# Macaron block with routed experts: router logits, shared expert and store order ahead of the experts, on one core

## The chip, the cores and the metric

One core of a Trainium2 chip runs the whole program. The metric is the device time of one execution in microseconds (us), lower is better.

## The reference, cut to what matters

```
x = x + 0.5 * ffn(layernorm(x))      # first routed layer, f1
x = x + attention(layernorm(x))      # 16 heads, X is (4, 512, 512)
x = x + 0.5 * ffn(layernorm(x))      # second routed layer, f2, same weights

def ffn(h):                          # E=64 experts, K=6, H=512, F=192, CAP=96
    logits = h @ gate_w                                  # (2048, 64)
    w, ids = grouped_topk(sigmoid(logits), bias)         # 4 of 8 groups, then 6 of 64
    y      = per expert, its first 96 tokens: silu(xb @ w_gate) * (xb @ w_up) @ w_down
    shared = silu(h @ ws_gate) * (h @ ws_up) @ ws_down   # inner width 192
    return scatter_add(y * w) + shared
```

All arithmetic of the layers is float32. There are 2048 tokens, in 16 tiles of 128.

## The kernel before, in words

Each engine has its instruction list written out by hand, and counting semaphores order the lists. The program runs five stages: the part before the experts of f1, the 64 experts of f1, attention, the part before the experts of f2 (its first 12 tiles and half of one shared up product lie inside the last attention steps), and the 64 experts of f2. The change touches the first and the fourth.

**Norm and transposition.** VectorE (DVE) takes moments of each tile (`dve_moments`, L784), a root with ScalarE (ACT) for each group (`dve_root`, `act_root`), and writes the normalised tile into one of four buffers XN (`dve_tile`, L800). Tile i waits there until the store of tile i-4 into the DRAM copy xn_d has landed (`s_xn`). TensorE (PE) transposes the tile (`pe_tile`, L265) and ACT copies it to xnT (`act_tile`, L581). In f1, group g+1 of moments and its root are issued ahead of the tiles of group g, on DVE and on ACT.

**Logits.** `pe_logits` (L273) multiplies per tile: the four blocks of xnT, 128 x 128, are stationary and the router's 64 columns move. It is issued one tile behind the transposition. The last one releases the sigmoid (`act_route`, L605). A float32 product counts as two instructions in the trace.

**Shared expert.** `pe_shared_up` (L285) computes for a group of 512 tokens gate and up as four blocks of 96 columns, four products of 512 columns each, into the banks of ps[1] and ps[3]. ACT takes the silu (L588), DVE multiplies (`dve_shared_mul`, L809), and the next up product waits for that. `pe_shared_down` (L299) makes for each of four tiles two products with 96 rows each; ACT evicts and stores them (L598, L600).

**Routing.** `dve_route` works through the masks (L834 to L881), the eight largest per tile (L887), the indices and the keys (L903); PE transposes the keys (L313). Then twelve rounds of maximum and replacement follow (L914, L917), numbered r = 0 to 11, with the denominator (L921) in round 5, then twelve short rounds (L940, L943), PE's transposition L325, and the token lists (L945, L947). The multiplications of the shared expert stand between these steps on DVE's list: in f1 multiplication 0 after L881, 1 after the keys, 2 at r = 6, 3 after the token lists; in f2 0 ahead of all, 1 after L881, 2 at r = 2, 3 at r = 11. On PE, f1 runs up 1, keys, down 0, up 2, down 1, up 3, L325, down 2, down 3; f2 runs up 1, up 2, keys, down 0, up 3, down 1, down 2, L325, down 3.

**Experts.** GpSimd (POOL) gathers the 96 tokens of an expert (L1133) once the lists exist, PE transposes (L340) and computes gate and up (L355 with 128 weight columns, L359 with 64), and for each pair the down products (L372 with 128 rows, L376 with 64). The weights lie in a ring of six pairs; SyncE (SP) loads pair q when pair q-6 is through.

**SP's list in f1.** X in four loads, the router, a wait for all of X, the shared weights (`load_shared`, L1253 to L1255), X to the accumulator in four stores of 1 MB (`keep`, L1247), and then the stores of the 16 XN tiles (`store_xn`, L1259), with the four loads of W_in behind tiles 1, 3, 5 and 7. The parts of W_in for attention are split by ACT (L752, between tiles 8 and 15) and POOL (L1219) and stored by `store_parts`, ahead of the expert weights 1 to 4.

## Time and profile before

| | us |
|---|---|
| median of 3 runs | 1521.2 (1514.78 to 1522.2) |
| the profiled execution | 1513.97 |
| its span in the trace | 1512.2 |
| PE busy | 1325.0 (88%) |
| DVE, ACT, POOL busy | 660.0, 548.6, 521.2 |
| part before the experts of f1 | 0 to 159.3 |
| from the last transposition of attention's output to the experts of f2 | 1072 to 1169.3 |

In the trace, times count from the start of the span. A row of the timeline merges neighbouring instructions of one kind; what stands in square brackets is the idle time of that engine before it and what ended it. PEclk is the clock granted to TensorE, 1.00 for 2.4 GHz and 0.50 for 1.2 GHz.

### The profile page before, as it was taken

Reading aid. Unit: us, or ns where it says so; the run is one execution under the profiler, and the core shown is the slowest. Engines: PE = TensorE matmul, PEld = TensorE weight load, DVE = VectorE, ACT = ScalarE, POOL = GpSimd, SP = SyncE. Lnnn points to the kernel's source line nnn. Section 1 sums busy time; section 2 is a strip of 40 time slices with the busy share of each in tenths; the row PEclk is TensorE's granted clock in tenths of the full one; section 3 lists DMA queues with packets and bytes.
Section 4 is the critical chain, followed back from the end, with each engine's and each line's share of the span. In section 5 each row is a group of like instructions: output and inputs, shape, how many; then the busy total and the mean of one; then the engine's idle time right before and its main releaser. Section 6 shows DMA issues by size and latency. Waiting matters only on the chain.

```text
span 1512.2 us, 21658 instructions
## 1 busy us (share of the span) xinstructions
PE 1325.0 (88%) x7858; PEld 817.9 (54%) x7858; DVE 660.0 (44%) x1356; ACT 548.6 (36%) x1264; POOL 521.2 (34%) x417
## 2 busy tenths in 40 slices
PE   2999999999992588999999899989887999999990
PEld 2733666666661444554564464445433776667660
DVE  4687122222224666555654754622586222222220
ACT  1411211111111178786876886853112111111110
POOL 0321255455542742232222322200021355545544
PEclk8799999999996787999999999969998999999995
DMA  8795699999997544222532342221736799999977
GB/s 314 279 333 172 202 317 307 322 306 312 309 272 234 193 130 120 71 77 67 136 101 70 98 113 70 71 70 49 275 122 192 236 311 309 313 308 310 312 195 126
DMA packets 142826, 307.09 MB, mean 203 GB/s; under 512 B 19584, under 2 KB 30208, under 8 KB 140416
## 3 DMA queue, kind: packets, MB, share of 16 engines
q1 hardware_dynamic: 109344, 238.07, 48.9%
q0 software_dynamic: 23808, 57.69, 17.0%
q10 hardware_dynamic: 9568, 9.94, 1.9%
q8 instruction: 64, 1.05, 0.3%
q14 instruction: 42, 0.34, 0.1%
HBM read 222.54 MB, written 61.87 MB: 188 GB/s over the span
## 4 chain that ended last, share of the span: by engine, by line
PE 59%; DMA 16%; DVE 10%; issue 4%; POOL 4%; ACT 4%; SPq 1%; ACTq 0%; DVEq 0%; POOLq 0%
DMA buf<-xn_d,tok 10%; PE ps L355 8%; PE ps L470 6%; PE ps L414 5%; PE ps L372 5%; PE ps L285 5%; PE ps L458 4%; PE ps L359 4%; PE ps L481 4%; PE ps L426 3%; PE ps L376 3%; PE ps L340 2%; PE ps L399 2%; PE ps L299 2%; PE ps L273 2%
## 5 line engine op out<-in xcount | busy, mean ns | idle before, releaser
L355 PE MATMUL ps<-bufT,gu 128*128 128x96 f32 x2048 | 251.4, 276 | 0.5 <-ACT bufT L631 0.5
L355 PEld LDWEIGHTS ps<-bufT,gu 128*128 128x128 f32 x2048 | 240.2, 193 | 2.4 <-issue 1.6
L1133 POOL DMA_INDIRECT buf<-xn_d,tok x128 | 127.7, 998 | 300.5 <-DVE osb L968 224.0
L1037 DVE TENSOR_REDUCE Mx<-ps 128x1 f32<-128x512 f32 x256 | 168.7, 684 | 106.9 <-PE ps L426 106.4
L961 DVE TENSOR_TENSOR h<-sg,ps 128x96 f32<-128x96 f32 x128 | 32.5, 254 | 399.2 <-ACT sg L637 263.8
L671 ACT ACTIVATE ps<-ps,Mx 128x512 f32<-128x512 f32 x256 | 171.4, 670 | 46.3 <-DVE Mx L1037 41.9
L697 ACT ACTIVATE PT<-ps 128x512 f32<-128x512 f32 x256 | 152.7, 603 | 69.5 <-PE ps L458 67.8
L637 ACT ACTIVATE sg<-ps 128x192 f32<-128x192 f32 x128 | 42.3, 330 | 329.7 <-PE ps L359 314.9
L458 PE MATMUL ps<-St 98*128 98x512 f32 x256 | 123.0, 491 | 6.4 <-ACT PT L697 5.9
L372 PE MATMUL ps<-wd,h 128*96 128x512 f32 x256 | 126.3, 616 | 2.3 <-DVE hr L962 2.3
L1175 POOL TENSOR_TENSOR t<-t,rp 128x512 f32<-128x512 f32 x32 | 41.1, 1284 | 248.7 <-DVE t L1022 245.3
L285 PE MATMUL ps<-xnT,wsgu 128*96 128x512 f32 x256 | 114.8, 607 | 12.7 <-DVE hTs L809 12.7
L968 DVE TENSOR_SCALAR osb<-ps,buf 96x512 f32<-96x512 f32 x128 | 89.9, 742 | 80.0 <-PE ps L376 80.0
L631 ACT COPY bufT<-ps 128x384 f32<-128x384 f32 x128 | 61.0, 478 | 169.7 <-PE ps L340 159.6
L426 PE MATMUL ps<-St 96*128 96x512 f32 x256 | 104.3, 428 | 15.7 <-DMA St<-HL 9.2
L359 PE MATMUL ps<-bufT,gu 128*64 128x96 f32 x2048 | 113.4, 253 | 0.0
L414 PE MATMUL ps<-xT,wqk 128*128 128x512 f32 x384 | 104.2, 409 | 4.3 <-DVE xT L1008 4.1
L470 PE MATMUL ps<-PT,V 128*32 128x512 f32 x512 | 104.6, 692 | 0.6 <-ACT PT L697 0.5
L359 PEld LDWEIGHTS ps<-bufT,gu 128*64 128x64 f32 x2048 | 89.2, 137 | 12.1 <-issue 0.2
L458 PEld LDWEIGHTS ps<-St 98*128 98x128 f32 x256 | 50.1, 200 | 82.8 <-issue 56.5
L340 PEld LDWEIGHTS ps<-cst,buf 96*128 96x128 f32 x512 | 46.8, 140 | 78.5 <-DMA buf<-xn_d,tok 50.4
L414 PEld LDWEIGHTS ps<-xT,wqk 128*128 128x128 f32 x384 | 74.3, 196 | 27.2 <-DVE HL L1028 6.0
(145 smaller groups left out, 1708.8 us busy)
## 6 DMA issues: line engine op xcount, KB each, us to landing
gu<-in_L_ffn_w_gate SPq DMA_DIRECT2D x64, 768.0 KB
gu<-in_L_ffn_w_up SPq DMA_DIRECT2D x64, 768.0 KB
wd<-in_L_ffn_w_down SPq DMA_DIRECT2D x64, 512.0 KB
St<-HL SPq DMA_DIRECT2D x192, 128.0 KB, 2.3
wr<-in_L_ffn_w_down SPq DMA_DIRECT2D x128, 128.0 KB
wqk<-wqk_d SPq DMA_DIRECT2D x16, 1024.0 KB, 5.2
xn_d<-XN SPq DMA_DIRECT2D x32, 256.0 KB, 2.3
X<-in_L_attn_X SPq DMA_DIRECT2D x4, 1024.0 KB, 10.9
```

The lines of the kernel that those rows point to most:

```text
L285: t = e.matmul(bank(2 + j if j < 2 else 4 + j)[0:FH, :], f.wsgu[:, c, j // 2, FH * (j % 2):FH * (j % 2) + FH], f.xnT[:, c, S * gq:S * gq + ...
L355: e.matmul(bk[:, CAP * j:CAP * j + CAP], w[:, c, 0:128], f.bufT[x % 3][:, c, :], start=(c == 0), stop=(c == 3))
L359: t = e.matmul(bk[o:o + 64, CAP:2 * CAP], w[:, c, 128:F], f.bufT[x % 3][:, c, :], start=(c == 0), stop=(c == 3), tile_position=(0, o), ski ...
L372: e.matmul(bank(4 + k)[0:CAP, :], f.h[(2 * q + k) % 4][:, :], wd[:, k, :], start=True, stop=False, skip_group_check=True)
L414: t = e.matmul(bk, wqk[u % 2][:, x, c, k, :], xT[y][:, c, :], start=(c == 0 and m == 0), stop=(c == 3 and m == 2))
L426: e.matmul(bank((4, 5, 7)[n % 3]), d[0:96, 0, hl, 128 * qt:128 * qt + 128], d[0:96, 1, hl, :], start=True, stop=True).then_inc(a_sc, 1)
L458: e.matmul(bank(2 + j % 2), d[0:98, 1, hl, 128 * kt:128 * kt + 128], d[0:98, 0, hl, :], start=True, stop=True).then_inc(a_ST, 1)
L470: t = e.matmul(bank(6)[32 * hl:32 * hl + 32, :], V[b % 2][:, kt, DH * h:DH * h + DH], PT[n % NP][:, :], start=(kt == 0), stop=(kt == 3), t ...
L671: e.activation(bk, bk, ACT.Exp, bias=Mx[:, qt, hl:hl + 1], accum_out=Dn[:, qt, hl:hl + 1]).then_inc(a_den, 1)
L697: e.activation(PT[n % NP][:, :], bank(2 + j % 2), ACT.Exp).then_inc(a_exp, 1)
L1037: e.tensor_reduce(Mx[:, qt, hl:hl + 1], bank((4, 5, 7)[n % 3]), AX, ALU.max, negate=True).then_inc(a_max, 1)
L1133: e.indirect_dma_start(out=f.buf[x % NB][:, :], out_offset=None, in_=f.xn_d, in_offset=bass.IndirectOffsetOnAxis(ap=f.tok[:, x:x + 1], axi ...
```

## The change

In f1, SP stores the normalised tiles first: `load_shared` comes behind tile 3, the W_in loads behind tiles 5, 7, 9 and 11, and `keep` behind the loads of expert pairs 1 to 3. The router's weights become stationary and 512 tokens move: one product group for four tiles, its result copied by ACT to lgT and turned back by four transpositions (`pe_turn_logits`) two tiles later. The shared expert's inner width is cut as 128 + 64: gate and up have a block of 128 columns each, and their blocks of 64 stand side by side in the array; down has one product with 128 rows and one with 64. The multiplication becomes two operations. ACT's split of W_in moves behind the sigmoid. PE's and DVE's orders change as shown. `pe_tiles` and `act_tiles` take the place of `pe_tile` and `act_tile` at all their calls; in attention the call of `pe_shared_up` for f2 is cut into part 0 (inside the last step) and part 1 (after it).

```
+        def pe_logits(e, f, g):
+            e.wait_ge(f_xT, 16 * f.n + 4 * g + 4)
...
+            bk = turn(e, (f.n, "lg", g), f_lgc, 4 * f.n + g + 1)
             for c in range(4):
+                t = e.matmul(bk[0:E, :], f.gw[:, c, :], f.xnT[:, c, S * g:S * g + S], start=(c == 0), stop=(c == 3))
+            t.then_inc(f_lgm, 1)
+        def pe_turn_logits(e, f, g):
+            e.wait_ge(f_lgc, 4 * f.n + g + 1)
+            for i in range(4 * g, 4 * g + 4):
+                t = e.transpose(bank(4 + i // 8)[...], f.lgT[g % 2][...], cst[0:E, C_ID:C_ID + E])
+            t.then_inc(f_lg, 1)
+        def pe_tiles(e, f, i):
+            pe_tile(e, f, i)
+            if i % 4 == 3:
+                pe_logits(e, f, i // 4)
+            if i % 4 == 1 and i > 4:
+                pe_turn_logits(e, f, i // 4 - 1)
+        def pe_shared_up(e, f, gq, parts=(0, 1)):
...
+            if 0 in parts:
                 for c in range(4):
+                    e.matmul(bank(2), gate[:, c, 0:128], x[:, c, :], start=(c == 0), stop=(c == 3))
+                for c in range(4):
+                    for w, o in ((gate, 0), (up, 64)):
+                        e.matmul(bank(3)[o:o + 64, :], w[:, c, 128:F], x[:, c, :], start=(c == 0), stop=(c == 3),
+                                 tile_position=(0, o), skip_group_check=True)
+            if 1 in parts:
+                for c in range(4):
+                    t = e.matmul(bank(6), up[:, c, 0:128], x[:, c, :], start=(c == 0), stop=(c == 3))
                 t.then_inc(f_up, 1)
         def pe_shared_down(e, f, gq):
...
-                for h in range(2):
-                    t = e.matmul(bank(i % 2), f.hTs[gq % 2][:, h, 128 * j:128 * j + 128], f.wsd[0:FH, h, :],
-                                 start=(h == 0), stop=(h == 1))
-                t.then_inc(f_dn, 1)
+                e.matmul(bank(i % 2), f.hTs[gq % 2][:, 0, 128 * j:128 * j + 128], f.wsd[:, 0, :], start=True, stop=False)
+                e.matmul(bank(i % 2), f.hTs[gq % 2][0:64, 1, 128 * j:128 * j + 128], f.wsd[0:64, 1, :], start=False, stop=True).then_inc(f_dn, 1)
         def pe_route(e, f):
+            pe_shared_up(e, f, 1)
             if f.n:
-                pe_shared_up(e, f, 1)
                 pe_shared_up(e, f, 2)
...
             pe_shared_down(e, f, 0)
-            if f.n:
-                pe_shared_up(e, f, 3)
-                pe_shared_down(e, f, 1)
-                pe_shared_down(e, f, 2)
-            else:
+            if not f.n:
                 pe_shared_up(e, f, 2)
-                pe_shared_down(e, f, 1)
-                pe_shared_up(e, f, 3)
+            pe_shared_down(e, f, 1)
+            pe_shared_up(e, f, 3)
+            pe_shared_down(e, f, 2)
+            pe_shared_down(e, f, 3)
             e.wait_ge(f_fst, 23 * f.n + 23)
             e.transpose(bank(4)[0:CAP, 0:E], f.first[:, :], cst[0:E, C_ID:C_ID + E]).then_inc(f_fT, 1)
-            if not f.n:
-                pe_shared_down(e, f, 2)
-            pe_shared_down(e, f, 3)
+        def act_tiles(e, f, i):
+            act_tile(e, f, i)
+            if i % 4 == 3:
+                g = i // 4
+                e.wait_ge(f_lgm, 4 * f.n + g + 1)
...
+                e.copy(f.lgT[g % 2][:, :], bank(has[f.n, "lg", g])[0:E, :]).then_inc(f_lgc, 1)
         def act_route(e, f):
...
+            if not f.n:
+                for c in range(4):
+                    e.wait_ge(s_wf[c], 16)
+                    e.copy(wh[c][:, :], wf[c][:, :].bitcast(F32)).then_inc(w_hi, 1)
             act_shared_silu(e, f, 0)
         def dve_shared_mul(e, f, gq):
...
-            e.tensor_tensor(f.hTs[gq % 2][:, :, :], f.sgs[:, :, :], ps[3][0:FH, :, :], ALU.mult).then_inc(f_hs, 1)
+            e.tensor_tensor(f.hTs[gq % 2][:, 0, :], f.sgs[:, 0, :], bank(6), ALU.mult)
+            e.tensor_tensor(f.hTs[gq % 2][0:64, 1, :], f.sgs[0:64, 1, :], bank(3)[64:128, :], ALU.mult).then_inc(f_hs, 1)
         def dve_route(e, f):
             e.tensor_reduce(rank, grp(P1), AX, ALU.add).then_inc(f_step, 1)
+            if not f.n:
+                dve_shared_mul(e, f, 0)
...
-            dve_shared_mul(e, f, f.n)
+            if f.n:
+                dve_shared_mul(e, f, 1)
...
-                if r == 2 and f.n:
+                if r == (2 if f.n else 3):
                     dve_shared_mul(e, f, 2)
-                if r == 6 and not f.n:
-                    dve_shared_mul(e, f, 2)
-                if r == 11 and f.n:
+                if r == (6 if f.n else 8):
                     dve_shared_mul(e, f, 3)
...
-            if not f.n:
-                dve_shared_mul(e, f, 3)
         def sp(e):
             load_router(e, f1)
-            for g in range(4):
-                e.wait_ge(s_x[g], 16)
-            load_shared(e, f1)
-            for g in range(4):
-                keep(e, f1, g)
             for i in range(NT):
                 store_xn(e, f1, i)
-                if i in (1, 3, 5, 7):
-                    c = i // 2
+                if i == 3:
+                    load_shared(e, f1)
+                if i in (5, 7, 9, 11):
+                    c = i // 2 - 2
...
             for q in range(1, 4):
                 load(e, f1, q)
+            for g in range(4):
+                e.wait_ge(s_x[g], 16)
+                keep(e, f1, g)
             e.wait_ge(s_y, 64)
```

The rest of the diff is names, shapes of the buffers, and the calls that follow from these.

## Rows read from the trace of the kernel before

**Rows 1.** Windows: us, busy time (x) of PE, PEld, DVE, ACT, POOL, PEclk, DMA share, GB/s

```profile
150.00:570.00 420.00, 359.89 (x2782) 251.24 (x2781) 139.93 (x314) 95.39 (x235) 199.07 (x161) 0.93 0.88 263
1200.00:1480.00 280.00, 265.26 (x2284) 189.13 (x2280) 71.03 (x174) 44.73 (x113) 140.06 (x114) 0.98 1.01 290
```

**Rows 2.** Timeline of the start, DVE: the normalised tiles 0 to 3, then 4 and 5

```profile
16.16 2.70 DVE L800 TENSOR_SCALAR XN<-X,MV,sm 128x512 f32<-128x512 f32 x4
35.55 1.41 DVE L800 TENSOR_SCALAR XN<-X,MV,sm 128x512 f32<-128x512 f32 x2 [9.81 <-DMA xn_d<-XN]
```

**Rows 3.** Timeline of PE, transpositions and logits, at either clock

```profile
53.10 1.81 PE L273 MATMUL ps<-gw,xnT 128*128 128x64 f32 x8
61.69 0.61 PE L265 MATMUL ps<-cst,XN 128*128 128x128 f32 x4
62.13 1.00 PE L273 MATMUL ps<-gw,xnT 128*128 128x64 f32 x8
```

**Rows 4.** Windows of the start, PE alone: us, PE busy (x), PEclk, DMA share, GB/s

```profile
28.50:30.00 1.50, 0.00 (x0) 0.50 1.05 411
54.00:55.50 1.50, 1.50 (x9) 0.50 0.16 60
```

**Rows 5.** Timeline of f1's sigmoid, shared expert and keys, by ACT, PE and DVE

```profile
64.57 1.02 ACT L605 ACTIVATE R<-ps 128x1024 f32<-128x1024 f32 x1
64.25 13.93 PE L285 MATMUL ps<-xnT,wsgu 128*96 128x512 f32 x32
81.64 15.67 PE L285 MATMUL ps<-xnT,wsgu 128*96 128x512 f32 x32 [3.46 <-DVE hTs L809]
77.46 1.22 DVE L875 TENSOR_REDUCE R<-R 128x128 f32<-128x1024 f32 x1
93.34 1.23 DVE L903 SCALAR_TENSOR_TENSOR R<-R,R 128x1024 f32<-128x1024 f32 x1
98.02 7.03 PE L299 MATMUL ps<-wsd,hTs 96*128 96x512 f32 x16
99.54 1.22 DVE L914 MAX8 lst<-ps 128x8 f32<-128x1024 f32 x1
102.12 1.23 DVE L914 MAX8 lst<-keyT 128x8 f32<-128x1024 f32 x1
132.60 0.20 DVE L934 COPY cand<-lst 64x96 f32<-64x96 f32 x1
142.63 0.26 PE L325 MATMUL ps<-cst,first 64*96 64x64 f32 x1 [3.24 <-DVE first L940]
```

**Rows 6.** Timeline, then the tile view of buf: the first gather, its landing, the first expert

```profile
144.35 1.24 POOL L1133 DMA_INDIRECT buf<-xn_d,tok  x1 [25.74 <-DVE tok L947]
159.29 0.85 PE L340 MATMUL ps<-cst,buf 96*128 96x96 f32 x8 [0.78 <-ACT XN L598]
DMA to landing us min/median/max: 4.9/4.9/4.9
```

**Rows 7.** Timeline of PE in narrow windows: a change of product form at the first down pair

```profile
170.67 0.59 PE L372 MATMUL ps<-wd,h 128*96 128x512 f32 x1
171.19 0.67 PE L376 MATMUL ps<-wr,hr 64*96 64x512 f32 x2
171.70 0.60 PE L376 MATMUL ps<-wr,hr 64*96 64x512 f32 x2
```

**Rows 8.** Timeline around f2's routing, by PE, ACT, DVE and POOL

```profile
1078.00 1.02 ACT L605 ACTIVATE R<-ps 128x1024 f32<-128x1024 f32 x1
1158.48 0.34 PE L325 MATMUL ps<-cst,first 64*96 64x64 f32 x1 [6.60 <-DVE first L940]
1158.75 9.72 PE L299 MATMUL ps<-wsd,hTs 96*128 96x512 f32 x16
1161.53 1.09 POOL L1133 DMA_INDIRECT buf<-xn_d,tok  x1 [26.18 <-issue]
1169.25 0.85 PE L340 MATMUL ps<-cst,buf 96*128 96x96 f32 x8 [0.78 <-ACT XN L598]
```

More of the change, by code:

```diff
@@ L174, in macaron_kernel @@
         s_all = sem("s_all")
-        f_bs, f_mv, f_ve, f_sq, f_rs, f_xn, f_tr, f_xT, f_lg = [sem("f_" + x) for x in (
-            "bs", "mv", "ve", "sq", "rs", "xn", "tr", "xT", "lg")]
+        f_bs, f_mv, f_ve, f_sq, f_rs, f_xn, f_tr, f_xT, f_lgm, f_lgc, f_lg = [sem("f_" + x) for x in (
+            "bs", "mv", "ve", "sq", "rs", "xn", "tr", "xT", "lgm", "lgc", "lg")]
         f_up, f_si, f_hs, f_dn, f_shc = [sem("f_" + x) for x in ("up", "si", "hs", "dn", "shc")]
@@ L213, in __init__ @@
                 f.keyT = at("keyT", A2 + 32 * KB, [128, T // 2])
-                f.sgs = at("sgs", A2 + 36 * KB, [FH, 2, S])
-                f.hTs = [at("hTs", A2 + 40 * KB, [FH, 2, S]), at("hTs", A2 + 4 * KB, [FH, 2, S])]
+                f.lgT = [at("lgT", A2 + 2 * KB * j, [E, S]) for j in range(2)]
+                f.sgs = at("sgs", A2 + 36 * KB, [128, 2, S])
+                f.hTs = [at("hTs", A2 + 40 * KB, [128, 2, S]), at("hTs", A2 + 4 * KB, [128, 2, S])]
                 A3 = A2 + 44 * KB
@@ L282, in pe_shared_up @@
             e.wait_ge(f_xT, 16 * f.n + 4 * gq + 4)
-            for j in js:
+            if 0 in parts:
                 for c in range(4):
-                    t = e.matmul(bank(2 + j if j < 2 else 4 + j)[0:FH, :], f.wsgu[:, c, j // 2, FH * (j % 2):FH * (j % 2) + FH],
-                                 f.xnT[:, c, S * gq:S * gq + S], start=(c == 0), stop=(c == 3))
-            if js[-1] == 3:
+                    e.matmul(bank(2), gate[:, c, 0:128], x[:, c, :], start=(c == 0), stop=(c == 3))
[3 more added lines that the diff above has]
+                                 tile_position=(0, o), skip_group_check=True)
@@ L559, in pe @@
             pe_attention(e)
[L560 removed]
+            pe_shared_up(e, f2, 0, (1,))
             for i in range(12, NT):
[L562 to L565 removed]
+                pe_tiles(e, f2, i)
+            pe_turn_logits(e, f2, 3)
             pe_route(e, f2)
@@ L587, in act_shared_silu @@
                 e.wait_ge(f_hs, 4 * f.n + gq)
-            e.activation(f.sgs[:, :, :], ps[1][0:FH, :, :], ACT.Silu).then_inc(f_si, 1)
+            e.activation(f.sgs[:, :, :], ps[1][:, :, :], ACT.Silu).then_inc(f_si, 1)
         def act_shared_down(e, f, gq):
@@ L747, in act @@
                     if i >= 0:
-                        act_tile(e, f1, i)
-                        if i in (8, 10, 12, 14):
-                            c = i // 2 - 4
-                            e.wait_ge(s_wf[c], 16)
-                            e.copy(wh[c][:, :], wf[c][:, :].bitcast(F32)).then_inc(w_hi, 1)
+                        act_tiles(e, f1, i)
             act_route(e, f1)
@@ L875, in dve_route @@
             e.tensor_reduce(rank, grp(P1), AX, ALU.add).then_inc(f_step, 1)
+            if not f.n:
+                dve_shared_mul(e, f, 0)
             e.wait_ge(f_step, 21 * f.n + 11)
@@ L948, in dve_route @@
                                    op0=ALU.add, op1=ALU.subtract).then_inc(f_tokd, 1)
-            if not f.n:
-                dve_shared_mul(e, f, 3)
         def dve_experts(e, f):
```

61 lines of the change are left out of this document (22 added, 39 removed).

## The prediction

> **What bounds the kernel now.** I read the windows first. The stretch of experts is full of transfers: DMA share 0.88 over 420 us that hold f1's experts and the turn to attention, 1.01 over 280 us of f2's, while PE is also nearly always busy [rows 1]. The change leaves the experts' work alone, and a full ring of twelve experts' weights stands ready before they start, so I take a stage of experts as a block of fixed length: what the stage before it gains or loses passes on one to one. What counts is two moments, the first expert of f1 (159.29 us, [rows 6]) and of f2 (1169.25, [rows 8]).
>
> In f1 the timeline of DVE shows where the start is lost: tiles 0 to 3 are normalised by 18.9 us, tile 4 only at 35.55, after 9.81 us in which DVE waited for the store of tile 0 to land [rows 2]; that store stood on SP's queue behind the wait for X, the shared weights and 4 MB of `keep`. From there PE paces, with transpositions and logits at its lower level: eight logits instructions take 1.81 us, later 1.00 [rows 3], and the granted clock is 0.50 with PE idle at 28.5 us and still 0.50 with PE without a gap at 54 us [rows 4]. The sigmoid comes at 64.57. From it to the first expert are 94.7 us [rows 5, 6], in which PE and DVE pass the lead to and fro: DVE's route to L875, up 1, the keys, the twelve rounds, the token lists.
>
> In f2 the same stretch is 1078.00 to 1169.25, 91.25 us, and L325 comes 80.5 us after the sigmoid [rows 8].
>
> **Durations that I use.** A float32 instruction of 512 columns is 0.43 us apart from the next (13.93 / 32, and 7.03 / 16, [rows 5]), at half the clock 0.86. A transposed tile is 0.44 us of PE time (0.61 with the last one's end, [rows 3]), twice that at the lower level. A round is 2.58 us (102.12 - 99.54), the list's end from L934 to L325 is 10.0, DVE from the sigmoid's start to the end of L875 is 14.1, and from there to the end of the keys 15.9, of which one multiplication is 1.1: 14.8 without it, 1.8 up to L881 and 13.0 from there [rows 5].
>
> **Products.** An up product was 32 instructions, 13.8 us. Now it is 8 + 8 of 128 columns and 16 of 64 columns that stand in pairs: like [rows 7], where two instructions of L376 start together at 171.19 and two at 171.70. So 24 slots, 10.3 us, **3.4 less** each. A down product keeps 16 instructions, 6.9 us. But its forms now alternate, 128 rows, 64 rows, 128 rows. In [rows 7] the L372 before L376 starts at 170.67 and L376 at 171.19, 0.09 above the pace, and the next start is at 171.70, 0.08 above it: 0.17 us for a change of form. The Trainium skill, TensorEngine Tiling, Key Properties, says that changing the tiling mode drains TensorE. By that rule the new down products pay at every change; without it they cost what they did. What is not shown is whether a product with 64 rows that stands at position 0 changes the form at all. Bounds: nothing, and 8 changes x 0.17 = 1.4 us for each group. I take 1.4, since the nearest row has the same 64 rows; down becomes 8.2 us, and up with its two changes 10.65.
>
> **Logits.** Before, a tile took 8 instructions in 0.84 us, the group of four 3.4; now a group takes 8 instructions of 512 columns, 3.4, and four short transpositions (0.4) and an ACT copy (0.5) more. No gain in work. Its price is that ACT waits at tile 3, 7, 11, 15 for the whole group, and the next root stands behind that on ACT.
>
> **Start of f1.** Store 0 goes out at 17 us and has 11 us to land before anyone wants it. Tile 3 is turned and copied by 21.0, group 0's product follows (6.8 us at the lower level; up 1 below shows 512-column products bringing the clock back, so I take 5.4), copy at 27.0, root 2 and its five DVE steps to 28.4: tile 4 is **7 us** earlier than 35.55. Tiles 4 to 7, turn, product 1 and its copy: 36.3; root 3, tile 8 at 37.7; tiles 8 to 11 and product 2 to 45.0; tiles 14 and 15 wait for stores 10 and 11, which share the queues with two W_in loads (46.5); product 3 ends about 52.4, copy and turn: sigmoid at about 54.5, **10 us earlier**. Bounds: 11 earlier if nothing waits; with all four products at the lower level the same sum gives 70, 5.5 later. ACT's four splits move behind the sigmoid, where ACT has nothing to do until up 0 ends, 10 us later: free, and without that cover silu 0 would wait for them. POOL's halves of them end before POOL is wanted for the route. The split parts' stores, `keep` and the loads of pairs 1 to 4 come later on SP's queue than now, but PE wants pair 1 only after the first expert, over 60 us on: free too.
>
> **f1 from the sigmoid** (times from it). DVE: 14.1, then multiplication 0 in two operations, 1.3 (as L903's 1.23 for 1024 columns, and a second start): 15.4. PE has ended up 0 at 10.1 and idles over 5 us, so up 1 pays what it pays now (15.67 against 13.93 after 3.46 idle, 1.7): ends 28. DVE has the keys at 15.4 + 14.8 = 30.2; keys turned 31.2 (before 33.6). Four rounds on, at 41.9, DVE comes to multiplication 2, but PE has down 0 to 39.4 and up 2 to 50.1, silu 51.1: DVE **stands still 9 us**. Multiplied at 52.4; down 1 ends 58.3, up 3 68.9, silu 70.0. Rounds 4 to 8 and the denominator end 66.9, wait for it: 71.3. Three rounds, 6.4, and 10.0: L325 at 87.7, against 78.1 now. Now the experts follow 16.6 us after L325, since down 2 and 3 lie there; after the change they lie before it, and the gather does: 6.6 us from L325 to landed (144.35 + 4.9 - 142.63, [rows 6]). 94.4 against 94.7: **no change**.
>
> **Start of the experts.** PE idles now for some 10 us around L325, so the clock falls. After such a gap down 3 took 9.72 us in f2 against 6.9 [rows 8], 2.8 lost; the experts' products of 96 columns bring it back as well, I assume: **+2.5** in f1 and +2.5 in f2 (there the 2.8 of down 3 is in the 91.25 already). Bounds: 0, and 13 (below).
>
> **f2.** In attention's last steps twelve tiles' logits become three products, equal; two turns and ACT's waits in front of the exponentials: **+1.5** (bounds -1, +3). After attention half an up product less (-3.4) but a whole product, copy and turn behind the last tile instead of 0.5 (+3.8, and three tiles' logits less, while the normalised tiles come no sooner): about **0**. From the sigmoid: multiplication 0 at 4.8, up 1 to 17.1 with its 1.7, multiplication 1 at 20.8 (DVE's route), up 2 with 1.7 again to 33.1, keys 33.9, turned 34.8. Multiplication 2 at 44.4 (down 0 ends 43.0); down 1 now goes ahead of up 3: 51.2, 61.9, silu 62.9. DVE reaches r = 6 at 56.3 and waits 6.6 us; before, multiplication 3 stood at r = 11. Done 64.2, five rounds 11.6, 10.0: L325 at 85.8, **5.3 later** than now. Then 7.9 to landed (1161.53 + 4.9 - 1158.48): 93.7 against 91.25, **+2.4**.
>
> **Sum.** -10 + 0 + 2.5 in f1, +1.5 + 0 + 2.4 + 2.5 in f2: -1.1 us. The profiled execution took 1513.97, which lies 7 below the median of 1521.2 (a spread as large as any effect here), so I put it at 1519 against that median. About 0.5%, 7.6 us, is what a measurement can tell from none.
>
> **Rivals.** *Faster:* products with 64 rows at position 0 change no form. Then two downs ahead of multiplication 3 are 2.7 us shorter in each layer, -5.4, and with the clock back at once at the experts another -2 to -3: 1511. For: the rows show the charge only where two row positions alternate. Against: nothing else in the kernel has 64 rows. *Slower, the clock at the first experts:* the stream of 128-column weight loads and 96-column products is close in shape to the router's 64-column products, which ran without a gap at 0.50 [rows 4]. If it stays there until the first down pair, the three experts ahead of it double (they took 10 us, from 159.29 to the first L372, three instructions before 170.67) and the pair's own 2.9 too: 13 us instead of 2.5, in both layers, +21: 1540. It decides once the low stretch is over some 9 us. Against: f2's experts follow a gap now, but with down 3 between. *Slower, at the start:* the new logits, 64 of 128 array columns, do not raise the clock: sigmoid at 70, 15.5 more than forecast: 1534.
>
> **Chances.** Forecast 0.42 (own range 1512 to 1526), faster rival 0.32, the two slower 0.13 each. The range reaches down to 1504 for both ends of the unknown terms together (all free, -5.4 - 5 - 2.5 and the start's last 1), and up to 1534. Faster 0.32, same 0.42, slower 0.26.
>
> **What would show it.** In the changed profile: tile 4 near 28 us and the first sigmoid near 54; logits at 0.43 us an instruction from product 1 on; DVE idle some 9 us before multiplication 2 of f1 and 6 before multiplication 3 of f2; L325 87 us behind its sigmoid in both; down products of 8.2 us, up of 10.7; a granted clock of 0.50 for a few us at each first expert. It is wrong if DVE does not wait in the rounds (then 5 to 9 us are won), if down stays at 6.9, or if a stage of experts changes its length.

## The result: 1542.2 us, 1.2% slower

| | median us | lowest to highest | runs | ratio to before, 95% interval |
|---|---|---|---|---|
| before | 1521.7 | 1514.8 to 1527.6 | 4 | |
| changed | 1542.2 | 1532.5 to 1543.8 | 4 | 1.0123 (1.0063 to 1.0183) |

The forecast was 1519 with a range of 1504 to 1534. The kernel became 20 us slower, the side that had a chance of 0.26, and it lies 8 us outside the range. The profiled execution of the changed kernel took 1542.1 us (span 1540.3), its own median; that of before lay 7 us below its median, so the two profiles differ by 28.1 us where the medians differ by 20.5. Every kernel below was run beside the kernel before in the same set of runs, whose medians for before are 1517.6 to 1520.4 us, so across sets the ratios are the better comparison. A run over 1.5% above the fastest of its kernel counts as slow and is left out; that concerns two of the ten runs of one kernel, the one with the stores first, a down product moved and the new logits.

The first line of the changed kernel's page (before: see the table above the prediction):

```profile
span 1540.3 us, 21364 instructions
```

The same windows as [rows 1], moved by some 20 us in f2 (columns: us, busy time of PE, PEld, DVE, ACT and POOL, PEclk, DMA share, GB/s):

```profile
150.00:570.00 420.00, 347.88 (x2720) 249.04 (x2719) 135.35 (x315) 79.70 (x197) 198.68 (x162) 0.91 0.88 258
1220.00:1500.00 280.00, 266.36 (x2337) 190.84 (x2335) 70.14 (x174) 46.17 (x116) 140.73 (x115) 1.00 1.03 297
```

The DMA share in the stages of experts is what it was. A stage-by-stage table of the two profiles shows where they differ (us; every number is the difference of two starts in a timeline):

| stage | before | changed |
|---|---|---|
| start to f1's sigmoid | 64.6 | 54.1 |
| f1's sigmoid to the first expert's transposition | 94.7 | 105.2 |
| first expert to the first down pair, f1 | 10.0 | 13.3 |
| f1's down pairs, first to last | 290.3 | 297.6 |
| attention, to its last output product | 581.4 | 592.9 |
| from there to f2's sigmoid | 13.3 | 13.6 |
| f2's sigmoid to the first expert | 91.2 | 92.1 |
| first expert to the first down pair, f2 | 10.0 | 13.9 |
| f2's down pairs | 294.6 | 295.9 |

The start was won as forecast (54.06 against 54.5), and by the first expert it is gone. The two largest rows behind it, attention with 11.5 us and f1's down pairs with 7.3, are in code that nobody edited; the section on the prediction comes back to them. These rows are picked from the timelines of ACT, POOL, DVE and PE in the changed kernel, from its first tiles to that expert:

```profile
26.22 2.73 DVE L812 TENSOR_SCALAR XN<-X,MV,sm 128x512 f32<-128x512 f32 x4
20.89 3.65 PE L276 MATMUL ps<-xnT,gw 128*64 128x512 f32 x8 [0.68 <-ACT xnT L588]
54.06 1.02 ACT L621 ACTIVATE R<-ps 128x1024 f32<-128x1024 f32 x1
54.98 5.58 ACT L625 CAST wh<-wf 128x1536 fp32r<-128x1536 f32 x4
56.52 14.89 POOL L1231 TENSOR_TENSOR wf<-wf,wh 128x1536 fp32r<-128x1536 f32 x4 [56.08 <-ACT wh L625]
56.44 0.69 DVE L855 TENSOR_TENSOR R<-R 128x512 f32<-128x512 f32 x1
57.05 3.97 DVE L856 TENSOR_TENSOR R<-R 128x512 f32<-128x512 f32 x1
61.06 3.53 DVE L858 TENSOR_TENSOR R<-R 128x256 f32<-128x256 f32 x1
...
68.07 3.63 DVE L860 TENSOR_TENSOR R<-R 128x256 f32<-128x256 f32 x1
71.73 0.42 DVE L862 TENSOR_TENSOR R<-R 128x256 f32<-128x256 f32 x1
81.06 5.42 PE L303 MATMUL ps<-xnT,wsgu 128*128 128x512 f32 x8 [16.96 <-DVE hTs L822]
86.42 3.65 PE L306 MATMUL ps<-xnT,wsgu 128*64 128x512 f32 x16
98.77 1.12 PE L322 MATMUL ps<-wsd,hTs 128*128 128x512 f32 x2
99.82 1.12 PE L323 MATMUL ps<-wsd,hTs 64*128 64x512 f32 x2
117.10 0.69 DVE L821 TENSOR_TENSOR hTs<-sgs,ps 128x512 f32<-128x512 f32 x1 [9.56 <-ACT sgs L604]
153.96 0.26 PE L343 MATMUL ps<-cst,first 64*96 64x64 f32 x1 [2.20 <-DVE first L954]
159.23 0.90 PE L355 MATMUL ps<-cst,buf 96*128 96x96 f32 x4 [5.01 <-DMA buf<-xn_d,tok]
```

Read the four DVE operations from 57.05 to 71.73 (L856 and L858 to L860, of which L859 is left out). L862 behind them, with 256 columns, takes 0.42 us; L858 to L860, of the same form and size, take 3.53 to 3.63. They are not longer work: in exactly this stretch POOL runs its four subtractions of the split of W_in (L1231, 14.89 us, 3.7 each), which the change moved behind the sigmoid. DVE gets through one operation for each of POOL's. ACT's four copies (L625), which moved too, end at 60.56, and L860 is as slow at 68.07 as L858 at 61.06, so it is not they. PE then has nothing for 16.96 us before up 1, against 3.46 in [rows 5].

### The profile page after: what moved, and what is told of

Its sections match the earlier page's. It is cut to its first block, busy times and chain, and to the rows that moved or that the text cites. A ratio compares the mean times of both kernels' runs of the same rounds, so it can differ in the third digit from the quotient of the medians.

```text
span 1540.3 us, 21364 instructions
## 1 busy us (share of the span) xinstructions
PE 1314.8 (85%) x7698; PEld 782.0 (51%) x7698; DVE 669.5 (43%) x1364; ACT 553.3 (36%) x1272; POOL 522.6 (34%) x417
## 4 chain that ended last, share of the span: by engine, by line
PE 59%; DMA 15%; DVE 11%; issue 5%; ACT 4%; POOL 4%; SPq 0%; ACTq 0%; DVEq 0%; POOLq 0%
PE ps L370 9%; DMA buf<-xn_d,tok 9%; PE ps L429 5%; PE ps L485 5%; PE ps L387 5%; PE ps L473 4%; PE ps L374 4%; PE ps L496 4%; PE ps L441 3%; PE ps L391 3%; PE ps L355 3%; PE ps L414 2%; PE ps L303 1%; ACT ps L687 1%; DMA xn_d<-XN 1%
## 5 line engine op out<-in xcount | busy, mean ns | idle before, releaser
L370 PE MATMUL ps<-bufT,gu 128*128 128x96 f32 x2048 | 255.0, 279 | 9.0 <-issue 8.1
L370 PEld LDWEIGHTS ps<-bufT,gu 128*128 128x128 f32 x2048 | 243.6, 195 | 11.8 <-issue 10.7
L713 ACT ACTIVATE PT<-ps 128x512 f32<-128x512 f32 x256 | 152.9, 604 | 63.7 <-PE ps L473 61.9
L429 PE MATMUL ps<-xT,wqk 128*128 128x512 f32 x384 | 107.1, 418 | 5.3 <-DVE xT L1020 5.0
L355 PE MATMUL ps<-cst,buf 96*128 96x96 f32 x512 | 72.1, 265 | 29.0 <-DMA buf<-xn_d,tok 27.3
L374 PEld LDWEIGHTS ps<-bufT,gu 128*64 128x64 f32 x2048 | 90.3, 138 | 12.2 <-issue 0.5
L473 PEld LDWEIGHTS ps<-St 98*128 98x128 f32 x256 | 50.8, 203 | 89.0 <-issue 63.5
L355 PEld LDWEIGHTS ps<-cst,buf 96*128 96x128 f32 x512 | 48.1, 144 | 87.9 <-DMA buf<-xn_d,tok 62.6
```

What stands on the lines that cost most here:

```text
L355: t = e.transpose(bank(x % 2)[:, CAP * c:CAP * c + CAP], f.buf[x % NB][:, 128 * c:128 * c + 128], cst[0:CAP, C_ID:C_ID + CAP])
L370: e.matmul(bk[:, CAP * j:CAP * j + CAP], w[:, c, 0:128], f.bufT[x % 3][:, c, :], start=(c == 0), stop=(c == 3))
L374: t = e.matmul(bk[o:o + 64, CAP:2 * CAP], w[:, c, 128:F], f.bufT[x % 3][:, c, :], start=(c == 0), stop=(c == 3), tile_position=(0, o), ski ...
L429: t = e.matmul(bk, wqk[u % 2][:, x, c, k, :], xT[y][:, c, :], start=(c == 0 and m == 0), stop=(c == 3 and m == 2))
L473: e.matmul(bank(2 + j % 2), d[0:98, 1, hl, 128 * kt:128 * kt + 128], d[0:98, 0, hl, :], start=True, stop=True).then_inc(a_ST, 1)
L713: e.activation(PT[n % NP][:, :], bank(2 + j % 2), ACT.Exp).then_inc(a_exp, 1)
```

## The experiments

**Was it POOL that held DVE?** The theory: DVE's operations whose inputs both lie in SBUF cannot start while POOL runs one that reads SBUF. The rival: the new cut of the shared expert and the orders cost it. From both sides: the split alone moved back, and the split alone moved into the kernel before. A third run repeats the changed kernel. The first edit (act_route loses the four copies in turn; the second kernel is that of before with the opposite edit):

```diff
                         act_tiles(e, f1, i)
+                        if i in (8, 10, 12, 14):
+                            c = i // 2 - 4
+                            e.wait_ge(s_wf[c], 16)
+                            e.copy(wh[c][:, :], wf[c][:, :].bitcast(F32)).then_inc(w_hi, 1)
```

> The changed kernel, with ACT's split copies back behind tiles 8, 10, 12 and 14. Theory A (POOL's subtractions hold DVE up: five DVE operations of the route took 3.5 to 4.0 us beside them instead of 0.4 to 0.7, 13 us in all): L856 to L860 go back to under 1 us each, L325's counterpart comes 10 to 13 us earlier, the first expert of f1 near 148 to 150 us, the total some 11 us less than the changed kernel. The sigmoid may come up to 4 us later, since POOL now meets DVE at tiles 12 to 15. Rival B (the operations are slow by themselves or by the transfers beside them): the five stay at 3.5 us and the first expert near 159.

Measured: 1529.8 us (10 runs), ratio 1.0081 (1.0043 to 1.0118); from f1's sigmoid to the first expert 92.4 us instead of 105.2. The sigmoid itself came at 61.9 us.

> The kernel before, with only ACT's split copies moved behind the sigmoid of f1. Theory A: four DVE operations of the route stretch to 3.5 us each; DVE leads there, up 1 comes 10 to 13 us later, the first expert of f1 at 169 to 172 us instead of 159.3, total 10 to 13 us more than before. If the late split were free, as the prediction had it: within 2 us of before.

Measured: 1527.1 us (10 runs), ratio 1.0052 (1.0017 to 1.0086); the same stretch 107.1 us instead of 94.7. In this stretch the two edits give -12.8 and +12.4 us. The medians moved by less: the second kernel lies 9.5 us above before, the first 7.5 us below the repeat of the changed kernel in the same set. The timeline of the changed kernel with the split back, at the same lines of DVE:

```profile
64.93 0.68 DVE L856 TENSOR_TENSOR R<-R 128x512 f32<-128x512 f32 x1
65.65 0.42 DVE L858 TENSOR_TENSOR R<-R 128x256 f32<-128x256 f32 x1
66.78 0.43 DVE L862 TENSOR_TENSOR R<-R 128x256 f32<-128x256 f32 x1
```

and that of before with the split moved late:

```profile
64.26 14.88 POOL L1219 TENSOR_TENSOR wf<-wf,wh 128x1536 fp32r<-128x1536 f32 x4 [63.82 <-ACT wh L609]
64.79 3.95 DVE L843 TENSOR_TENSOR R<-R 128x512 f32<-128x512 f32 x1
68.77 3.53 DVE L845 TENSOR_TENSOR R<-R 128x256 f32<-128x256 f32 x1
```

Without POOL the step from L856 to L862 is 1.85 us (64.93 to 66.78), with it 14.68 (57.05 to 71.73): 12.8 us, the whole of what the edit moves. The Trainium skill, SBUF — State Buffer, Who interferes with whom, says that a VectorE instruction with two SBUF inputs contends with a GpSimd instruction that reads SBUF, and that the shared ports are an exclusive lock. These rows agree: 0.42 us of work takes 3.5, nearly one subtraction of POOL.

With the split back, 12 us over the before of its set (1517.6) stay even so. The changed kernel was repeated:

> The changed kernel once more, unaltered, for a second profile. The stretches that the change does not touch took longer in its profile than before: the experts of f1 from first to last down product 297.6 us against 290.3, from the last scatter issue of f1 to the last product of attention 611.6 against 600.2. If that is the scatter of executions, a second profile differs from the first in them by several us, up or down; if the change causes it, it shows the same 7 and 11 us again.

Measured: 1537.3 us (4 runs), ratio 1.0128 (1.0055 to 1.0200), the same loss as the first time. The two long stages that nobody edited are long again, 296.8 us in f1's down pairs and 590.6 in attention. One stage differed: its first sigmoid came at 61.3 us instead of 54.1. Two of its four new logits products ran at the lower clock, 6.1 us instead of 3.65; one of them:

```profile
32.48 6.08 PE L276 MATMUL ps<-xnT,gw 128*64 128x512 f32 x8 [0.68 <-ACT xnT L588]
```

**Do the new orders cost the rest?** On top of the split, PE's, ACT's and DVE's orders in the route were set back, so that down 2 and 3 of f1 again stand behind L325.

```diff
             e.transpose(bank(4)[0:CAP, 0:E], f.first[:, :], cst[0:E, C_ID:C_ID + E]).then_inc(f_fT, 1)
+            if not f.n:
+                pe_shared_down(e, f, 2)
+            pe_shared_down(e, f, 3)
...
-                if r == (6 if f.n else 8):
+                if r == 11 and f.n:
                     dve_shared_mul(e, f, 3)
```

> The changed kernel with the split back and the orders of PE, ACT and DVE from the sigmoid on as before, so that of the change only the stores, the logits and the 128 + 64 columns stay. Theory A with the order as a second loss: DVE does not wait 9.6 us before multiplication 2 and 3.4 before 3 of f1; first expert of f1 near 150 or earlier, the stretch from f2's sigmoid to its first expert 3 to 5 us shorter than the 92 of the changed kernel; total 1505 to 1515. If the orders cost nothing: as the kernel with the split back alone.

Measured: 1545.6 us (4 runs), ratio 1.0214 (1.0132 to 1.0296). Not faster but the slowest of all. What is left in it of the change are the stores, the logits and the cut in 128 + 64. Its PE timeline around the gap before L347 (which is L325 of before):

```profile
141.73 0.34 PE L347 MATMUL ps<-cst,first 64*96 64x64 f32 x1 [5.51 <-DVE first L964]
142.00 2.07 PE L322 MATMUL ps<-wsd,hTs 128*128 128x512 f32 x2
...
172.05 2.07 PE L323 MATMUL ps<-wsd,hTs 64*128 64x512 f32 x2
174.90 1.51 PE L362 MATMUL ps<-cst,buf 96*128 96x96 f32 x8 [0.78 <-ACT XN L621]
```

and two PE windows there (columns: us, PE busy, PEclk, DMA share, GB/s):

```profile
145.00:150.00 5.00, 5.00 (x6) 0.50 0.64 191
165.00:170.00 5.00, 5.00 (x6) 0.50 0.14 52
```

Down 2 and 3, 16 products, ran from 142.0 to 174.9 at a granted clock of 0.50 with PE never idle: 32.9 us for work of 16.9 at full clock. The clock fell in the gap of 5.5 us and did not come back as long as products with 128 and with 64 rows alternated. That the alternation holds it down is one theory; the rival is that the gap alone, or the place, does it.

**Does the alternation hold the clock down?** The same kernel, only that the second product of each tile also has 128 rows. Rows 64 to 127 of its weights are a second copy of rows 0 to 63, and its operand comes from one multiplication of all 128 rows. For the last 64 inner columns this kernel leaves out silu(gate) times up: gate and up are each multiplied by their own silu, so the shared expert's result is not the reference's. The rest is computed as before.

```diff
-                e.matmul(bank(i % 2), f.hTs[gq % 2][0:64, 1, 128 * j:128 * j + 128], f.wsd[0:64, 1, :], start=False, stop=True).then_inc(f_dn, 1)
+                e.matmul(bank(i % 2), f.hTs[gq % 2][:, 1, 128 * j:128 * j + 128], f.wsd[:, 1, :], start=False, stop=True).then_inc(f_dn, 1)
...
-            e.tensor_tensor(f.hTs[gq % 2][0:64, 1, :], f.sgs[0:64, 1, :], bank(3)[64:128, :], ALU.mult).then_inc(f_hs, 1)
+            e.tensor_tensor(f.hTs[gq % 2][:, 1, :], f.sgs[:, 1, :], bank(3), ALU.mult).then_inc(f_hs, 1)
...
+            e.dma_start(f.wsd[64:128, 1, :], ws_down[128:F, :]).then_inc(s_fw, 16)
```

> The kernel with the split and the orders back, with one more edit: the second down product takes 128 rows instead of 64 (the upper 64 hold data that don't belong there, so the shared expert's sum is not the reference's; everything else is computed). Theory C (alternating products of 128 and 64 rows drain at each change, 0.2 us, and do not bring the clock back once it has fallen): down products stand 0.43 us an instruction apart, 6.9 us a group instead of 8.4; behind L325's counterpart of f1, where the 32 down instructions took 33 us without a break at 0.50, they take 15 to 18; first expert of f1 15 us earlier, total about 20 us less than that kernel. Rival: the low clock there comes from something else, and the stretch stays at 27 us or more.

Measured: 1518.8 us (10 runs), ratio 1.0000 (0.9977 to 1.0024); 27 us faster than with the alternation, with the same number of PE instructions. PE's timeline:

```profile
138.27 0.34 PE L347 MATMUL ps<-cst,first 64*96 64x64 f32 x1 [8.36 <-DVE first L964]
138.54 2.07 PE L322 MATMUL ps<-wsd,hTs 128*128 128x512 f32 x2
...
142.11 1.40 PE L322 MATMUL ps<-wsd,hTs 128*128 128x512 f32 x2
...
155.45 0.85 PE L362 MATMUL ps<-cst,buf 96*128 96x96 f32 x8 [0.78 <-ACT XN L621]
```

The gap before it is even longer (8.36 us), and after 4 us the clock is back: 16.9 us from 138.5 to the expert, not 32.9. Nor is the start of the experts slow (10.0 us to the first down pair, against 13.7). In f2 the same shows: from its sigmoid to the first expert 88.5 us, against 95.7. So the products with 64 rows between those with 128, not the gap, keep the clock low. It is not the mean number of rows either: the kernel before has 96 rows in every product, the same mean, and its down 3 came back from 0.50 within 9.72 us after a gap of 6.60 [rows 8]. Whether the change of form or the 64 rows by themselves do it is not shown, since no run has products with 64 rows alone.

**The parts alone, on the kernel before.** The cut in 128 + 64 alone:

```diff
-                for h in range(2):
-                    t = e.matmul(bank(i % 2), f.hTs[gq % 2][:, h, 128 * j:128 * j + 128], f.wsd[0:FH, h, :],
-                                 start=(h == 0), stop=(h == 1))
-                t.then_inc(f_dn, 1)
+                e.matmul(bank(i % 2), f.hTs[gq % 2][:, 0, 128 * j:128 * j + 128], f.wsd[:, 0, :], start=True, stop=False)
+                e.matmul(bank(i % 2), f.hTs[gq % 2][0:64, 1, 128 * j:128 * j + 128], f.wsd[0:64, 1, :], start=False, stop=True).then_inc(f_dn, 1)
```

(with its up products, multiplication and loads as in the change).

> The kernel before with the shared expert's cut alone: 128 + 64 columns up, 128 + 64 rows down, in before's order. Up products 10.9 us instead of 13.8, down 8.4 instead of 6.9. If the clock is no matter: the first expert of f1 within 3 us of before (up is shorter, two downs behind the lists are 3 longer), f2's the same, total within 4 us of before. Theory C: one or both groups of down products behind a gap stay at 0.50 throughout, 8 to 16 us each, total 1525 to 1545.

Measured: 1540.1 us (4 runs), ratio 1.0132 (1.0104 to 1.0160). From f1's sigmoid to the first expert it takes 108.2 us (before 94.7), in f2 95.6 (91.2), and the experts' starts 12.5 and 13.5 us (10.0 and 10.0): 24 us together, of which the shorter up product gives 2.7 back after attention (10.6 against 13.3). The median's loss is 22. Its PE timeline shows the same long low stretch, 138.05 to 170.95:

```profile
138.05 2.07 PE L305 MATMUL ps<-wsd,hTs 128*128 128x512 f32 x2
...
170.95 1.51 PE L345 MATMUL ps<-cst,buf 96*128 96x96 f32 x8 [0.78 <-ACT XN L603]
```

The stores first alone, in SP's order of the change:

```diff
             load_router(e, f1)
-            for g in range(4):
-                e.wait_ge(s_x[g], 16)
-            load_shared(e, f1)
-            for g in range(4):
-                keep(e, f1, g)
             for i in range(NT):
                 store_xn(e, f1, i)
-                if i in (1, 3, 5, 7):
-                    c = i // 2
+                if i == 3:
+                    load_shared(e, f1)
+                if i in (5, 7, 9, 11):
+                    c = i // 2 - 2
...
+            for g in range(4):
+                e.wait_ge(s_x[g], 16)
+                keep(e, f1, g)
             e.wait_ge(s_y, 64)
```

> The kernel before with SP's order alone changed: tiles stored first, shared weights behind tile 3, W_in behind tiles 5 to 11, keep behind expert pairs 1 to 3. The forecast's reading of the start (tile 4 waits 9.8 us for its store) says: tile 4 near 26 us, sigmoid 8 to 10 us earlier, near 55 to 57, and total 1508 to 1512. If PE's pace at the lower clock holds the tiles anyway: sigmoid above 60 and total within 4 us of before.

Measured: 1509.9 us (9 runs), ratio 0.9930 (0.9902 to 0.9957). The sigmoid comes at 52.5 us, 12 earlier than before and earlier than in the changed kernel, with the old logits. The stretch behind it gives nothing back (92.2 us against 94.7), so the first expert starts 14.6 us earlier, but the median is only 8.3 us lower; in the profile f1's down pairs take 5.8 us longer (296.1 against 290.3) and f2's 1.4. DVE's timeline at its start:

```profile
26.03 2.70 DVE L800 TENSOR_SCALAR XN<-X,MV,sm 128x512 f32<-128x512 f32 x4
38.81 8.47 DVE L800 TENSOR_SCALAR XN<-X,MV,sm 128x512 f32<-128x512 f32 x4 [1.39 <-DMA xn_d<-XN]
```

The second row shows POOL's hold once more: four of these normalisations take 8.47 us where the first four take 2.70, since the split lies beside them, but here it costs less than the stores' order wins.

**Stores first and one down product moved.** On top of the former, in f1 multiplication 3 goes into the second rounds and down 2 ahead of L325, so that one down stands before that gap and one behind.

```diff
+                pe_shared_down(e, f, 2)
             e.wait_ge(f_fst, 23 * f.n + 23)
             e.transpose(bank(4)[0:CAP, 0:E], f.first[:, :], cst[0:E, C_ID:C_ID + E]).then_inc(f_fT, 1)
-            if not f.n:
-                pe_shared_down(e, f, 2)
             pe_shared_down(e, f, 3)
```

> The kernel with the stores first, and in f1 multiplication 3 inside the second rounds and down 2 ahead of L325 instead of behind it, so that down 3 alone covers the first gather. From the rows of before: down 2 ends 146.2 where the lists end 142.6, L325 3.6 later, down 3 6.9: the first expert 5 to 6 us earlier than with the stores alone. Total 1503 to 1508. Rival: the clock falls in a gap somewhere and takes it back.

Measured: 1496.7 us (4 runs), ratio 0.9857 (0.9823 to 0.9892). PE meets no gap before the transposition (L326), and a group of down takes 7.03 to 7.13 us:

```profile
128.58 7.03 PE L299 MATMUL ps<-wsd,hTs 96*128 96x512 f32 x16
135.55 0.26 PE L326 MATMUL ps<-cst,first 64*96 64x64 f32 x1
135.73 7.13 PE L299 MATMUL ps<-wsd,hTs 96*128 96x512 f32 x16
143.65 0.96 PE L339 MATMUL ps<-cst,buf 96*128 96x96 f32 x8 [0.78 <-ACT XN L597]
```

The expected 1503 to 1508 was missed on the fast side, and not by the stretch that was edited: the first expert starts at 143.65 us, only 1.0 earlier than with the stores alone (144.68), where 5 to 6 were expected. It was run again, in another set:

> The kernel with the stores first and down 2 ahead of L325 once more, unaltered. Its 4 runs gave 1496.7, the kernel that only holds f2's down 2 back gave 1508.9 over 10 runs with the same length of f2's route, and the two profiles differ by 10.6 us in attention's body, which neither edits. If that body scatters from one set of runs to another, this repetition lies between 1497 and 1509, clearly below before all the same; if the hold itself cost the 12 us, it gives 1497 again.

Measured: 1502.4 us (6 runs), ratio 0.9887 (0.9850 to 0.9924). Two sets of one kernel differ by 6 us; the win over before is 1.1 to 1.4%. The stores alone give 0.7%, and this kernel 0.4 to 0.7% more. Here the first expert starts at 139.83, 4.9 us earlier than with the stores alone, about what the moved down was expected to give. The two profiles differ in up 1 behind its gap, first this kernel's first profile, then its second:

```profile
71.00 15.67 PE L285 MATMUL ps<-xnT,wsgu 128*96 128x512 f32 x32 [4.48 <-DVE hTs L808]
68.88 13.97 PE L285 MATMUL ps<-xnT,wsgu 128*96 128x512 f32 x32 [2.62 <-DVE hTs L808]
```

So the rival, a gap elsewhere that takes it back, came in the first profile. That this profile is the shorter one all the same (span 1492.0 against 1498.3) comes from stages that the edit does not touch (attention 576.8 us against 582.6, the shortest of all profiles), and is luck as far as the record shows.

**Does the rest of the change add to this kernel?** The new logits on top of it:

```diff
-        def pe_logits(e, f, i):
+        def pe_logits(e, f, g):
...
+                t = e.matmul(bk[0:E, :], f.gw[:, c, :], f.xnT[:, c, S * g:S * g + S], start=(c == 0), stop=(c == 3))
```

> The kernel with stores first and down 2 ahead, with one edit more: the changed kernel's logits (router's weights stationary). They take no less of PE and add copies, turns and ACT's waits; four products of 512 columns in the start may bring the clock back. By the four profiles with these logits the first sigmoid falls between 54 and 68 us, against 52.5 and 52.9 with the old ones and the stores first: so 2 to 10 us later at the start, 1 in attention's last steps, total 1499 to 1508 against 1497. If they pay: 1495 or less.

Measured: 1519.4 us (8 runs, 1507 to 1529), ratio 0.9998 (0.9958 to 1.0037): the win is gone. The sigmoid comes at 63.5 us, against 52.9 and 52.6 in the two profiles without them. Three of the four products run mostly at the lower clock (5.2 to 5.6 us); two of them:

```profile
21.70 5.43 PE L276 MATMUL ps<-xnT,gw 128*64 128x512 f32 x8 [0.67 <-ACT xnT L589]
45.34 5.56 PE L276 MATMUL ps<-xnT,gw 128*64 128x512 f32 x8 [1.33 <-ACT xnT L589]
```

Over all profiles the sigmoid stands at 52.5 to 53.8 us in the four kernels with stores first and the old logits, and at 54.1 to 68.0 in the seven with stores first and the new ones. The first number of this second group was the one that the forecast met, and that was luck.

**The orders of the change without its cut.** Split and cut set back; stores, logits and the new orders stay.

```diff
-            gate, up, x = f.wsgu[:, 0, :, :], f.wsgu[:, 1, :, :], f.xnT[:, :, S * gq:S * gq + S]
+            for j in js:
...
-            e.tensor_tensor(f.hTs[gq % 2][:, 0, :], f.sgs[:, 0, :], bank(6), ALU.mult)
-            e.tensor_tensor(f.hTs[gq % 2][0:64, 1, :], f.sgs[0:64, 1, :], bank(3)[64:128, :], ALU.mult).then_inc(f_hs, 1)
+            e.tensor_tensor(f.hTs[gq % 2][:, :, :], f.sgs[:, :, :], ps[3][0:FH, :, :], ALU.mult).then_inc(f_hs, 1)
```

> The changed kernel with ACT's split and the shared expert's 96-wide cut as before; the stores, the logits and the new orders stay. Adding up the parts: up products 2.9 us longer, so DVE waits longer before multiplications 2 and 3, first expert of f1 3 to 6 us behind its sigmoid's 92.4 of the kernel with the split back alone, f2's the same 3 to 6; down 1.5 us shorter each takes half of that back. Total 1528 to 1538 if the orders then cost what the waits say; if the cut was what hurt also in this order, 1520 or less.

Measured: 1541.0 us (4 runs), ratio 1.0159 (1.0106 to 1.0212). That is 3 us above the expected range. It differs from the kernel of the last paragraph by the orders alone, and is 21.6 us slower. Four stretches hold most of that: from the sigmoid to the first expert 97.2 against 88.4 us in f1 and 95.6 against 93.4 in f2, and from the first expert to the first down pair 13.6 and 13.9 against 10.0 and 10.0, 18.6 us together (the two profiles differ by 12.1, since other stages came out shorter). PE's timeline before f1's experts:

```profile
138.97 13.90 PE L316 MATMUL ps<-wsd,hTs 96*128 96x512 f32 x32
157.81 0.34 PE L338 MATMUL ps<-cst,first 64*96 64x64 f32 x1 [4.95 <-DVE first L948]
```

With all four downs ahead of the transposition, PE stands idle for 4.95 us before it and through the gather behind it; the first sixteen weight products of the experts, as the trace counts them, then take 3.62 us instead of 2.02. With the old cut the new orders only cost, measured against the best kernel's orders; against those of before no run has them alone.

**Can f2's gap be filled the same way?** In the best kernel f2's down 2 was held until the second rounds, to close the gap before its transposition.

```diff
                 pe_shared_down(e, f, 1)
+                e.wait_ge(f_cnd, 24 * f.n + 24)
                 pe_shared_down(e, f, 2)
```

> The same kernel (stores first, down 2 ahead, old logits) with down 2 of f2 held back until the second rounds begin, so that PE's gap lies ahead of it and not ahead of L325. Down 2 pays the low clock and ends about when the lists do, down 3 then runs at the full clock: 6.9 us instead of 9.7, and the first expert of f2 comes 2 to 3 us earlier after the sigmoid (90 instead of 92.5), or waits for the gather at 8 us behind L325. Total 1 to 3 us less, hardly to be told in the times. Rival: L325 comes later behind down 2, and nothing is won.

Measured: 1508.9 us (10 runs), ratio 0.9939 (0.9905 to 0.9973). A miss: the sigmoid of f2 to its first expert is 92.4 us, without the wait 92.5. PE's timeline there:

```profile
1142.99 7.13 PE L299 MATMUL ps<-wsd,hTs 96*128 96x512 f32 x16 [2.44 <-DVE cand L935]
1152.55 0.34 PE L327 MATMUL ps<-cst,first 64*96 64x64 f32 x1 [2.42 <-DVE first L940]
1152.82 10.09 PE L299 MATMUL ps<-wsd,hTs 96*128 96x512 f32 x16
```

The gap before the transposition is 2.42 us now instead of 5.1, and the clock still falls: down 3 takes 10.09 us, as it did without the wait (10.12) and nearly as in [rows 8]. The 12 us by which this run is above the first of the best kernel lie in stages that it did not edit (attention 587.4 us against 576.8); against the second set of the best kernel it is 6.5 above. That repeat (1502.4) lies between the two outcomes that its text names, so whether the wait costs anything in the total stays open; its own stretch shows nothing.

## Why the prediction was wrong

**The step that failed** is "ACT's four splits move behind the sigmoid, where ACT has nothing to do until up 0 ends, 10 us later: free", with "POOL's halves of them end before POOL is wanted for the route". It asked who else wants ACT and POOL, and not whom a busy POOL stops. The price is 12.8 us by the rows, 12.8 and 12.4 by the two edits. The trace of before has signs of it: beside a subtraction of POOL, DVE's normalisations take up to 2.9 us, otherwise 0.75. From the timelines of POOL and DVE in before:

```profile
55.38 3.43 POOL L1219 TENSOR_TENSOR wf<-wf,wh 128x1536 fp32r<-128x1536 f32 x1 [1.47 <-ACT wh L752]
56.48 2.86 DVE L800 TENSOR_SCALAR XN<-X,MV,sm 128x512 f32<-128x512 f32 x1 [1.41 <-issue]
```

With that term in the sum, 1519 would have become 1532, still inside the range; the 10 us from there to 1542 are not explained by this step. (The sum itself gives 1521.2 - 1.1 = 1520; the forecast of 1519 has a microsecond for which it gives no term.) The slower rival "the clock at the first experts" named 1540 and came close by its number alone: it needed 13 us more at each start of the experts, and 3.3 and 3.8 were measured. The rest of it, step by step:

- **Start.** Tile 4 at 26.2 us and the sigmoid at 54.06 (54.5 forecast) in one profile, 61.3 in the next. The mechanism of the stores was right. What was wrong is that the new logits were held to be worth nothing and to keep the clock: their products stayed low in some executions, which was the rival "slower, at the start" (70, 15.5 us); the seven profiles lie from the forecast, 54.1, up to 68.0, near that rival. Stores first with the old logits are both earlier and steadier.
- **f1 from the sigmoid.** L343 came 99.9 us behind the sigmoid, forecast 87.7; the difference of 12.2 is POOL's hold: with the split back it came 87.1 behind. The waits were right: 9.56 us before multiplication 2 (forecast 9), 9.27 with the split back. From L343 to the expert 5.3 us (6.6).
- **f2 from the sigmoid.** L343 85.6 us behind it (85.8), the wait before multiplication 3 7.17 us (6.6), the expert at 92.1 (93.7). Right.
- **Down and up.** A tile's two products take 2.11 us, a group 8.43 (8.2 forecast); without the changes of form it would be 6.87, so a change costs 0.20 us instead of 0.17. An up group takes 10.9 us (10.65). The Trainium skill, TensorEngine Tiling (Array Packing), Key Properties, has the drain at a change of tiling mode that the forecast weighed. The runs agree for a product with 64 rows at position 0: with 128 rows in both products a group at full clock takes 6.87 us (94.71 to 101.58 in that profile).
- **Start of the experts.** +3.3 and +3.8 us (2.5 each): the mechanism was right, the size low. The clock stays at 0.50 for the first 5 us and over, of windows of the changed kernel (PE alone):

```profile
159.00:164.00 5.00, 4.31 (x21) 0.50 0.62 175
164.00:169.00 5.00, 5.00 (x49) 0.75 0.16 45
```

- **Attention's tail.** Forecast +1.5; the last step took 49.6 us against 46.9, but the edited kernels with the old logits show 48.4 to 48.8 there and those with the new ones 48.1 to 49.9, so no cost as large can be told from scatter. After attention 13.6 against 13.3, forecast 0, and both of its terms show: 10.6 us with the new cut alone (forecast -3.4, measured -2.7) and 16.0 with the new logits alone (+3.8, measured +2.7).
- **Experts and attention as blocks of fixed length.** Not right in the profiled pair: +7.3 and +1.3 us in the down pairs, +11.5 in attention, in code that nobody edited. Over the fourteen profiles f1's down pairs take 290.3 to 297.6 us and attention 576.8 to 592.9; both profiles of the changed kernel lie near the top of the first (297.6 and 296.8; one other has 297.4) and at the top of the second (592.9 and 590.6). The kernel of the stores alone is at 296.1 and yet fast, and no edit was shown to move either stage. Why the changed kernel sits there stays open. These 19 us are nearly as much as the whole loss in medians (20.5), so the loss cannot be booked to the edited stages by the profiles alone.

What the parts are worth, in ratios to before: stores first -0.7%; the cut alone +1.3%; the split late +0.5%, though 12.4 us in its stretch; the new logits +1.1 to +1.4% on the best kernel (0.9998 against 0.9857 and 0.9887); the new orders, with 96 rows, +1.6% over those of the best kernel (1.0159 against 0.9998). They do not add: with the new orders the alternating downs are no longer behind the gap at L325, and beside the new cut these orders save 16 us (1529.8 against 1545.6 without them). In the changed kernel POOL's hold and the slow start of both stages of experts are shown, and they eat the start's win: -10.5 + 12.8 - 2.4 + 3.3 + 0.9 + 3.8, about +8. Of the other 12 us some are the start's own scatter (7.3 in the second profile); the rest is open, and the two stages that nobody edited have room for all of it.

## What to carry to other kernels

When work is moved, ask not only who waits for its engine but whom that engine stops: here each POOL subtraction over SBUF held one VectorE operation over SBUF for nearly its whole length (3.5 us for 0.42), so such work belongs where VectorE idles. Moving small stores ahead of bulk loads on one queue was the cheapest edit here, and the one of the three parts tried alone that paid. Before products are cut into uneven row counts, look at what stands ahead of them: behind a gap, an alternation of 128 and 64 rows ran at half the clock and cost 16 us in f1, where four shorter up products save 11.6 (2.9 each).

## What the runs showed of the hardware that was not expected

- **Alternating forms hold the clock down.** 32 instructions of 512 columns, in turn with 128 and 64 rows, ran for 32.9 us without a gap at a granted clock of 0.50; with 128 rows throughout they ran at full clock after 4 us. The kernel before with the cut alone did the same, 138.05 to 170.95. No run tells the alternation from the 64 rows by themselves. Without a gap ahead of them the same alternation stayed at full clock (2.11 us a tile in the changed kernel).
- **Gaps of one length can cost nothing or 3 us.** In the kernel with f2's down 2 held, one of 2.44 us left down 2 at full clock (7.13 us); the next, 2.42 us long and 7 us later, cost down 3 three microseconds (10.09).
- **VectorE went one operation per operation of GpSimd, four times in a row**: 512 columns in 0.68 us alone and 3.97 beside it, then 256 columns in 0.42 alone and 3.53 to 3.63 beside it, three times.
- **The router's products with 512 columns and 64 of the array's columns do not raise the clock reliably**: the product group of four tiles took 3.65 us at full clock and 5.2 to 6.1 in other executions of the same code.
